# Score masks summed by TensorE for the first tiles, attention's row maxima by halves of the heads, and a new instruction order

## The diff under test

For six tile steps (0, 1, 2, 4, 18 and 23) TensorE first adds the band mask into the banks of rough scores, with a product of the identity and the mask, and VectorE then takes the maxima of two heads with one plain reduction of a bank in place of a custom mask-and-maximum for each head. The step numbers follow from `tile_of(n) <= EDGE + 1 and pass_of(n) != 1 and not is_edge(n)`, EDGE being 3. In the attention, the transposes of the maxima (MM), their combination (UM) and their negated copies are done for eight heads at a time, so there are two such stages for each pair of tiles where there was one. The band mask has a semaphore of its own, and the copy of the edge mask, which waits for a load, is a stage K3 of its own. All order tables and bank tables are new; of them the starts of GpSimd's and SyncE's are shown, and where MM stands in TensorE's.

```diff
     "PE": (
...
-        "... F.7.4 U.2.1.0.1.0 U.2.0.0.1.0 B2.2.1.0.0 MM.1 "
+        "... F.7.2 F.7.4 U.2.1.1.1.1 MM.1.0 U.2.0.0.1.0 MM.1.1 U.2.3.0.0.1 ..."
...
     "POOL": (
-        "K2 K0 KA.0 KB.0 K1 RS.0 EH.3 WS.4~6 AN.0 RS.1 NR.0 A1.0.0 AM.0.0 ..."
+        "K0 K1 KA.0 K2 KB.0 RS.0 K3 RS.1 WS.4~5 AN.0 EH.3 WS.6 NR.0 A1.0.0 AM.0.0 ..."
...
     "SP": (
-        "X.5 X.0 X.6 X.4 X.3 X.7 X.1~2 WD.0~3 KS RT.0 XN.0 KE XN.1 WD.4 XN.3 WD.5~6 XN.2 XN.4 RT.1 ..."
+        "KS X.0 X.7 X.6 X.3 X.5 WD.0~1 X.4 X.2 X.1 WD.2~3 RT.0 KE XN.0 WD.4 RT.1 WD.5 XN.1 WD.6 XN.2~3 ..."
...
+        def rough_masked_by_sum(n):
+            return tile_of(n) <= EDGE + 1 and pass_of(n) != 1 and not is_edge(n)
...
                         banks = [work.fill(eng, use)[:, :].rearrange("p (m k) -> p m k", m=2) for use in banks_of_quad("s", n, quad)]
+                        summed = rough_masked_by_sum(n)
+                        if summed:
+                            if fresh(seen, "band"):
+                                eng.wait_ge(band_sem, 1)
+                            cols = slice(P if starts(n) else 0, 2 * P)
+                            for odd in range(2):
+                                eng.matmul(banks[odd][:, :, cols], ident_bf[:, :], band_bf[:, cols].rearrange("p (m k) -> p m k", m=1)
+                                           .to_broadcast([P, 2, cols.stop - cols.start]), start=True, stop=False)
                         for m in range(2):
                             i = 2 * quad + m
                             for odd in range(2):
@@ -943,7 +959,7 @@
                                 else:
                                     keys, to = ring_of(k_hi, half_rows(odd), i, None, n - 1), \
                                         banks[odd][:, m, :].rearrange("p (t k) -> p t k", t=2)
-                                last = eng.matmul(to, q_hi[half_rows(odd), i, n % RQ, :], keys, start=m == 0, stop=m == 1)
+                                last = eng.matmul(to, q_hi[half_rows(odd), i, n % RQ, :], keys, start=m == 0 and not summed, stop=m == 1)
                                 if m == 1:
                                     last.then_inc(work_ready, 1)
                     if stage == "M":
@@ -953,7 +969,7 @@
                     if stage == "C":
                         quad = at[1]
                         if fresh(seen, "band"):
-                            eng.wait_ge(edge_masks_sem, 1)
+                            eng.wait_ge(band_sem, 1)
                         if fresh(seen, "selectors"):
                             eng.wait_ge(selector_sem, 1)
                         eng.wait_ge(work.freed(("qk", n, 1)), work.turn(("qk", n, 1)))
@@ -966,6 +982,8 @@
                         nq = (mine.stop - mine.start) // P
                         own = None if nq == 2 else n if full(n) else n + 1
                         mask = band_edge_T if tile_of(n) == EDGE - 1 else band_bf
+                        if tile_of(n) == EDGE - 1 and fresh(seen, "edge"):
+                            eng.wait_ge(edge_masks_sem, 1)
                         def add_mask():
                             for odd in range(2):
                                 last = eng.matmul(banks[odd][:, :, mine], ident_bf[:, :], mask[:, mine]
@@ -1093,19 +1111,22 @@
                                 eng.matmul(banks[odd][:, (tiles - 1) * P:tiles * P], ident_bf[:, :], band_bf[:, P:2 * P], start=False,
                                            stop=True).then_inc(work_ready, 1)
                     if stage == "MM":
+                        half = at[1]
                         if two_blocks(n):
-                            eng.wait_ge(top_sem, top_done.value(n))
+                            eng.wait_ge(top_sem, top_done.value((n, half)))
                         else:
-                            for use in work.latest(rough_of(n)):
+                            for use in work.latest(rough_of(n, half)):
                                 eng.wait_ge(work.freed(use), work.turn(use))
-                        transposes((stage, n), [a_top[:, t, odd * KQ:(odd + 1) * KQ] for odd in range(2) for t in range(2)])
+                        transposes((stage, n, half), [a_top[:, t, odd * KQ + half * XH:odd * KQ + (half + 1) * XH]
+                                                      for odd in range(2) for t in range(2)])
                     if stage == "CC":
                         p, g, jp, pair_in = at
                         x = g * HG // 2 + pair_in
-                        if g == 0 and fresh(seen, ("negated", p)):
-                            eng.wait_ge(neg_sem, negated.value(p))
-                        if g > 0 and fresh(seen, ("negated_rest", p)):
-                            eng.wait_ge(neg_rest_sem, negated_rest.value(p))
+                        if fresh(seen, ("negated", p, g)):
+                            if g % 2 == 0:
+                                eng.wait_ge(neg_sem, negated.value((p, g // 2)))
+                            else:
+                                eng.wait_ge(neg_rest_sem, negated_rest.value((p, g // 2)))
                         banks = [st.fill(eng, ("attn", *use)) for use in heads_of_pair(at)]
                         last = [None, None]
                         for m in range(2):
...
@@ -1415,23 +1436,22 @@
                                                                  for head in range(HG))))
                             eng.activation(qT_of(p)[:, mine, t * P:(t + 1) * P], view, ACT.Copy).then_inc(work.freed(use), 1)
                     if stage == "MM":
-                        use = (stage, n)
+                        use, half = (stage, *at), at[1]
                         eng.wait_ge(work_ready, work.fills(use))
                         if n - 1 in QUERY_PAIRS:
-                            eng.wait_ge(neg_rest_sem, negated_rest.value(n - 1))
-                            eng.wait_ge(neg_sem, negated.value(n - 1))
+                            eng.wait_ge(neg_rest_sem, negated_rest.value((n - 1, half)))
+                            eng.wait_ge(neg_sem, negated.value((n - 1, half)))
                         else:
                             eng.wait_ge(work_ready, work.fills(*hidden_of(last_group[1])))
-                        eng.activation(negtop[:, :, :], work.of(use)[0:KQ, :].rearrange("p (a q) -> p a q", a=2), ACT.Copy,
+                        eng.activation(negtop[:, half, :, :], work.of(use)[0:XH, :].rearrange("p (a q) -> p a q", a=2), ACT.Copy,
                                        scale=-1.0).then_inc(work.freed(use), 1)
                         for t in range(2):
-                            for half in range(2):
-                                eng.wait_ge(work.freed(("part", n, t, half, 0)), work.turn(("part", n, t, half, 0)))
+                            eng.wait_ge(work.freed(("part", n, t, half, 0)), work.turn(("part", n, t, half, 0)))
                         eng.wait_ge(work.freed(use), work.turn(use))
                         for odd in range(2):
-                            row = odd * HR + NEG * AD
-                            last = eng.activation(qT_of(n)[row:row + KQ, 0:HG // 2, :], negtop[:, odd:odd + 1, :]
-                                                  .to_broadcast([KQ, HG // 2, PT]), ACT.Copy)
+                            row, x = odd * HR + NEG * AD, half * XH
+                            last = eng.activation(qT_of(n)[row:row + XH, x:x + HG // 2, :], negtop[:, half, odd:odd + 1, :]
+                                                  .to_broadcast([XH, HG // 2, PT]), ACT.Copy)
                         last.then_inc(neg_sem, 1)
                     if stage == "CC":
                         p, g, jp, _ = at
@@ -1533,13 +1553,18 @@
                         use = ("s", n, hp)
                         eng.wait_ge(work_ready, work.fills(use))
                         if n == 0 or is_edge(n):
-                            eng.wait_ge(edge_masks_sem, 1)
+                            eng.wait_ge(edge_masks_sem if is_edge(n) else band_sem, 1)
                         if work.has(("M", n - 2)):
                             eng.wait_ge(work_ready, work.fills(("M", n - 2)))
                         if n < 2:
                             eng.wait_ge(zeros_sem, 1)
                         keys = slice(P if starts(n) else 0, 2 * P)
                         mask = band_edge if is_edge(n) else band
+                        if rough_masked_by_sum(n):
+                            first = HD * (hp % 2) + 2 * (hp // 2)
+                            eng.tensor_reduce(top[:, n % 2, first:first + 2], work.of(use)[:, :].rearrange("p (m k) -> p m k", m=2)[:, :, keys],
+                                              AX_X, ALU.max).then_inc(work.freed(use), 1)
+                            continue
                         for m, h in enumerate(heads_in(hp)):
                             column = HD * (h % 2) + h // 2
                             rough = work.of(use)[:, m * 2 * P + keys.start:(m + 1) * 2 * P]
```

(70 more changed lines are left out.)

## What the kernel has to compute

```python
x = x + 0.5 * ffn_ref(layernorm(x))     # two layers, below
x = x + attn_ref(layernorm(x))          # 16 heads of 16, rmsnorm and rope on q and k, causal softmax
x = x + 0.5 * ffn_ref(layernorm(x))

def _layer(x, ...):                      # one layer of ffn_ref
    h = shift_token(x)
    q, k, v = jnp.split(h @ wqkv, 3, axis=-1)          # 8 heads of 64
    q, k = rotary_xpos(l2norm(q) * qs, l2norm(k) * ksc)
    o = local_attention(q, k, v)                       # window 128: own and previous block of keys
    x = x + o @ wo
    h = (h - mu) / jnp.sqrt(var + 1e-05) * lg + lb     # of shift_token(x)
    a, g = jnp.split(h @ w1 + b1, 2, axis=-1)
    return x + (a * jax.nn.gelu(g, approximate=False)) @ w2 + b2

def local_attention(q, k, v):
    ...
    mask = (i < j) | (i > j + WINDOW) | (j == -1)
    sim = jnp.where(mask, -jnp.finfo(sim.dtype).max, sim)
    attn = jax.nn.softmax(sim, axis=-1)
```

## Where the time went without the edit

| what | before |
|---|---|
| times of 3 runs | 840.69, 842.06, 922.77 us; median 842.06 |
| profiled execution, its own time | 841.75 us |
| its span on the slowest core | 839.9 us (cores 834.5 to 839.9) |
| granted TensorE clock, cores | 0.971 to 0.979 |

### Profiler output for the unedited kernel

The page is one execution under the profiler, slowest core; times in us unless marked ns, Lnnn a source line. Parts: engine busy times, 40 slices in busy tenths (PEclk is TensorE's granted clock), DMA queues, the critical chain, the costliest instruction groups (busy, mean ns, idle before and its releaser), DMA issues. The chain is left out here.

```text
span 839.9 us, 18123 instructions; the slowest of 8 cores (834.5 to 839.9 us)
## 1 busy us (share of the span) xinstructions
PE 757.6 (90%) x6072; PEld 615.0 (73%) x6072; DVE 491.1 (58%) x1318; ACT 523.5 (62%) x1106; POOL 377.9 (45%) x583
## 2 busy tenths in 40 slices
PE   1869999999999999997899999888699998898987
PEld 0648788899787788997565554546578997677987
DVE  5687755456766554544788788333766245666331
ACT  4534577667566477876567576875445756746763
POOL 3896552645767344344412050050864355853122
PEclk9989999999999999998999999999789999999999
DMA  7522000200204002010000021000211001110000
GB/s 182 124 49 55 11 11 9 74 17 10 48 11 109 11 11 58 5 34 9 1 20 2 1 67 39 8 20 2 68 38 51 22 14 50 43 26 5 5 14 26
DMA packets 47768, 28.50 MB, mean 34 GB/s; under 512 B 29039, under 2 KB 43582, under 8 KB 47678
## 3 DMA queue, kind: packets, MB, share of 16 engines
q1 hardware_dynamic: 47678, 27.33, 12.9%
HBM read 23.19 MB, written 0.66 MB: 28 GB/s over the span
## 5 line engine op out<-in xcount | busy, mean ns | idle before, releaser
L1846 POOL TENSOR_TENSOR actT_lo<-act,actT_hi 128x256 fp32r<-128x256 f32 (+4 forms) x84 | 58.0, 695 | 101.5 <-ACT actT_hi L1363 101.1
L1795 POOL TENSOR_TENSOR by_cos<-by_cos,by_sin 128x512 f32<-128x512 f32 x53 | 67.7, 1280 | 65.3 <-DVE by_sin L1516 64.7
L1452 ACT ACTIVATE a_probs<-st_ps 128x512 f32<-128x512 f32 (+1 forms) x144 | 73.2, 561 | 30.2 <-PE st_ps L1115 19.2
L889 PE MATMUL work_ps<-hnT_hi,w_hi 128*128 128x256 f32 (+3 forms) x308 | 90.9, 295 | 1.1 <-DVE by_sin L1516 0.5
L891 PE MATMUL work_ps<-hnT_hi,w_lo 128*128 128x256 f32 (+3 forms) x308 | 86.9, 282 | 0.0
L890 PE MATMUL work_ps<-hnT_lo,w_hi 128*128 128x256 f32 (+3 forms) x308 | 86.7, 281 | 0.0
L1303 ACT ACTIVATE probs<-st_ps 128x512 f32<-128x512 f32 (+1 forms) x108 | 55.2, 555 | 44.2 <-PE st_ps L971 22.6
L889 PE MATMUL work_ps<-wqkv_hi,hT_hi 128*128 128x512 f32 x160 | 72.7, 454 | 6.3 <-DVE hT_lo L1498 4.4
L1010 PE MATMUL o_ps<-v,probs 128*128 128x65 f32 x416 | 77.6, 275 | 0.0
L1691 DVE TENSOR_REDUCE top_of_block<-work_ps 128x1 f32<-128x512 f32 (+3 forms) x128 | 67.4, 583 | 11.3 <-PE work_ps L1087 5.4
L1594 DVE SCALAR_TENSOR_TENSOR act<-work_ps,b,act 128x256 f32<-128x256 f32 (+4 forms) x84 | 37.9, 460 | 59.6 <-ACT act L1351 41.0
(11 more groups left out here) (207 smaller groups left out, 2179.6 us busy)
## 6 DMA issues: line engine op xcount, KB each, us to landing
staged<-in_L_ffn_wqkv SPq DMA_DIRECT2D x15, 384.0 KB
rot<-in_rope_local SPq DMA_DIRECT2D x27, 128.0 KB, 2.4
x_shift<-x_tok SPq DMA_DIRECT2D x53, 56.0 KB, 1.8
staged<-in_L_ffn_w SPq DMA_DIRECT2D x8, 341.0 KB
staged<-in_L_ffn_w SPq DMA_DIRECT2D x8, 309.0 KB
staged<-in_L_ffn_wo SPq DMA_DIRECT2D x8, 256.0 KB
staged<-in_L_ffn_w SPq DMA_DIRECT2D x4, 384.0 KB
res<-in_L_attn_x SPq DMA_DIRECT2D x8, 128.0 KB, 3.7
```

The costliest lines, as they stand in the source:

```text
L889: eng.matmul(to, ahi, bhi, start=(k == 0), stop=False)
L1452: eng.activation(a_probs[:, turn % 2, head, cols], st.of(use)[:, cols], ACT.Exp).then_inc(st.freed(use), 1)
L1795: eng.tensor_tensor(by_cos[:, g, :], by_cos[:, g, :], by_sin[:, g, :], ALU.add).then_inc(rope_sem, 1)
L1846: eng.tensor_tensor(actT_lo[0:rows, m, 0:width], act[0:rows, m % 2, 0:width], actT_hi[0:rows, m, 0:width].bitcast(F32), ALU.subtract).then ...
```

## A guess before measuring

The prediction took TensorE, busy for 757.6 of 839.9 us, to bound the kernel. To 842.1 us it added 7.4 us of costs and took off about 10 us won back, giving 839.5 us, between 831 and 847.

## On the chip

Slower: a run takes 1.5% more time than it did.

The kernel after took 861.98 us in the median of 4 runs (854.92, 855.44, 868.51, 928.59), the kernel before, run beside it, 843.72 us. Two of the four runs had a die or a core at a lower clock, so the comparison is by the undisturbed runs: a ratio of 1.0148 with an interval of 1.0079 to 1.0217, which is 12.5 us slower on 843.7. The prediction was 839.5 us.

The account below looks back on a forecast made before the run.

Parts of the forecast that it names:

- What TensorE pays: On TensorE: 24 mask products at 0.25 us, 6.0 us, 4.5 counted; 12 small added transposes of maxima, 1.5 us counted.
- What is saved on VectorE: Maxima of six tile steps: 21.3 us become 13.9, 7.4 left; with the new order and startup about 10 us won back.
- the startup: TensorE idle for 7.1 of the first 20 us; the new order was expected to win back some of it.
- The halved maxima: In the attention: 12 small transposes of 0.27 us added, 1.5 us counted; scores half a set of heads earlier free little.
- The later first load: At the start: three mask loads issued before the first x_shift, which TensorE waits for; their issue took 1.4 us.
- The other side: TensorE's idle stretches at start and attention's ends shrink by a third of 82 us: about 815 us; over 2% faster, chance 0.05.

## Looking back

### Why the prediction was wrong

**The main cause.** The new lists of stages make TensorE wait more than the change saves. After is 1.5% slower, 12.5 us by times, in two parts of like size: by the traces 8.0 us before the attention and 7.1 in it, of which 1.4 are won back later. In the attention TensorE fills pairs of banks with rough scores in 0.5 us that VectorE takes 1.1 us to reduce, and the new order puts less other work between them. TensorE's waits for these reductions grew from 2.5 to 7.6 us, and its time at 1.2 GHz in this stretch from 9.4 to 17.5 us. The attention lost 7.1 us by this and by 1.8 us of added transposes. With the reductions made shorter in both kernels (over every fourth key), the new order lost 1.7 us there. Before the attention the new order is 8.0 us behind, 6.3 of them also with the mask products taken out. Between 60 and 370 us TensorE was idle for 9.9 us in place of 6.2. Those losses are spread over many short waits; the largest single step, about 3 us, lies at 140 to 160 us, where a product of the feed-forward waits 2.1 us for q_lo (the low part of the queries, which are split into a high and a low part) and the next pass waits for its weights' low parts, 0.6 to 1.1 us. That part was located, and no run undid it.

**What TensorE pays: nearly right.** The forecast priced 24 mask products at 0.25 us each, 6.0 us, and counted 4.5 of them, as two tiles fall where TensorE is idle. TensorE's mask products were 6.8 us busier (mean of eight cores). It priced the 12 extra transposes of maxima at 1.5 us; they took 1.8.

**What is saved on VectorE: the step that failed.** The forecast expected the change with its new order to win back TensorE's waits for VectorE and some of the startup, about 10 us, and took that off its sum. In place of that TensorE's idle time grew, from 80.5 to 85.1 us (means of eight cores here and below). The saving on VectorE was half of the 7.4 us that the forecast counted: VectorE was busy with the local maxima for 81.9 us before and for 78.2 with the mask products alone. A reduction of 512 columns takes 0.68 us, not the 0.58 of a group of mixed shapes, and the 0.444 us of one masked maximum is the length of a record that overlaps the next. The relief of TensorE is small too: with the mask products alone in the old order, 7.2 us more work on TensorE bought 1.0 us less idle time and the kernel was 2.8 us slower. In the new order the mask products bought 5.0 us less idle time for 6.8 us of work. And the new order with the halves, without mask products, had 9.6 us more idle time than before. In the kernel after the named waits did shrink (TensorE's idle time before the local rough scores and their mask products together fell from 13.3 to 7.6 us), but idle time rose before the attention's rough scores by 6.3, before the second product of the feed-forward by 4.8 and before the local scores that are exponentiated by 3.4 us. The mistake was to credit a new order with the waits that it removes and to charge nothing for those that it makes, when the diff replaced every list.

**The halved maxima: a cost left out.** The forecast said that halving frees little, since no wait above 1 us stood there, and counted 1.5 us on TensorE. Alone in the old order the halves cost 4.8 us. What was left out is ScalarE: the copies of negated maxima take as long for 8 heads as for 16, so that ScalarE does 3.7 us for a pair in place of 1.8. They stand ahead of the exponentials that TensorE waits for, 2.6 us at the third pair where it was 1.0 before, and 1.2 GHz follows on seven of eight cores. This is read from the traces; no run shortened these copies alone. In the new order that wait isn't there, and TensorE's idle time before the attention's final scores is 5.8 us in place of 8.9.

**The later first load: priced, but no cost shows.** The forecast took 1.4 us for mask loads ahead of the first x_shift. TensorE did start 1.7 us later, and with the first loads put back in their old order the ratio to before was 1.0141 in place of 1.0148. The times alone can't settle 1.7 us; by the trace the earlier start is used up by 28 us, in longer waits for VectorE's low parts.

**The other side and the range.** The only way off that the forecast named was faster, 815 us, by fewer waits. The opposite, that a new order brings new waits to a TensorE that is 90% busy, was as open from the profile and is what came; the range ended at 847 us and left it out. The chance for within 2% was 0.92, and the ratio's interval is 0.8 to 2.2% slower.

**What stays open.** Why the 8.0 us ahead of the attention are lost is known by place only. How much of the attention's 7.1 us belongs to the halves and how much to the order can't be said: the order was laid out for the halves (with whole maxima in the new order the kernel took 2.5% more than before), and the halves cost 0.6% without it.

### What to carry to other kernels

When VectorE reduces what TensorE produces and takes twice as long for it, TensorE's other work has to stand between the producing steps; an order that groups the producers loses time to the wait and then to the clock. Splitting a small step in two halves only its columns or rows, not its time, on an engine whose cost for 4 rows is that for 8; count the copies on every engine before the split. Treat a whole new order as a change of its own, with a range that is open to both sides.

### What the runs showed of the hardware

A copy on ScalarE took 0.63 us for 4x512 as for 8x512. On VectorE the copy of 4x512 took 0.42 us and that of 8x1536 0.95, so there the halves, which also have fewer columns in each copy, did save time per copy.

A kernel can lose 3.2 us to the clock at a place where its stages were not changed. At 280 us seven of eight cores of the kernel with mask products alone were at 1.2 GHz for 3.4 to 6.8 us, one of eight of before. All eight cores of the kernel with all new code in the old order were too. Whether the added products bring this about or the single execution does isn't shown.
